# The last output tile: x1 + b2 through TensorE, the bank read in place, the store in halves

## The chip, the cores and the metric

The kernel runs on the 8 cores of one Trainium2 chip. Each core works on 2 of the 16 sequences and exchanges nothing with the others. The metric is the device time in microseconds of the slowest core.

## What is computed

One post-norm transformer layer on x of 16 x 512 x 256, fp32. Cut to what matters:

```python
x1  = layernorm(x + attention(x))              # linear attention, 16 heads
h   = relu(x1 @ q(W1).T + b1)                  # q(): ternary weights -1, 0, 1
out = layernorm(x1 + h @ q(W2).T + b2)         # over the 256 channels, eps 1e-5
```

The last line is where the change lies. W2 maps 1024 hidden channels back to 256.

## The kernel before, in words

A core has NB = 2 sequences ("batches" b) of 512 tokens, each cut in NJ = 4 tiles j of 128 tokens on the partitions and D = 256 channels. The program is written out by hand, one instruction list for each engine, with semaphores between them.

- The first FFN product leaves the hidden layer as `h_hi` and `h_lo`, two fp32r parts whose sum is h, in NF = 8 chunks of 128 channels. The ReLU chunks are made by ScalarE and GpSimd (even chunks) and VectorE (odd ones).
- `x1` lies in `xs[b]` (128 x 4 x 256, fp32). `x1_plus_b2` (L736) adds b2 to it by an accumulating transfer of GpSimd's queue, one for each batch; its arrival is `s_x1b2[b]`. `x1_hi[b]` and `x1_lo[b]` hold x1 transposed, as input of the first FFN product; those of batch 0 are not read any more once that product is done for batch 0.
- `ffn2(b, j)` (L358) is the second product on TensorE: 8 chunks x 2 parts = 16 matmuls of 256 columns into one PSUM bank `F2[j]`. The eight calls come last in TensorE's list, batch 0 first. All matmuls are issued from the helper `mm`, so they carry L241. For j = 0 there is a wait inside the loop for each of the 8 chunks.
- `residual2(b, j)` (L651) on VectorE adds the bank to `xs[b]` (L655), takes bn_stats (L657) and bn_aggr (L659). `rstd_2` (L770) on GpSimd makes the reciprocal root by a power (L772), and `mean_shift2` (L774) the shift (L777).
- `normalise2(b, j)` (L491) on ScalarE writes the result of seven tiles in place. The last tile, (1,3), is normalised by VectorE instead, in `normalise_last` (L661, L665).
- SyncE stores batch 0 in one piece of 512 KB (L229) and batch 1 tile by tile, 128 KB each (L235), and waits for all stores at the end.

The functions that the diff touches and their callers:

Of the kernel before, what the change touches and what calls it, by code (L numbers as in the profile page):

```python
# [7 lines left out]
F32 = mybir.dt.float32  # L8
F32R = mybir.dt.float32r
ALU = mybir.AluOpType  # L10
# [3 lines left out]
P = 128  # L14
# [9 lines left out]
def attention_ffn_block(nc, x, lead, x_rest, lead_second, bqk, x_second, w1_t, w2_t, wvo_t, consts, bo_b2, out):  # L24

    NB, S, D = x.shape
    F = w1_t.shape[2]
    HD = D // HEADS
    NJ = S // P
    ND = D // P  # L30
    NF = F // P
# [3 lines left out]
    with ExitStack() as ctx:  # L35
# [3 lines left out]
        def per_batch(name, shape, dt=F32):  # L39
            return [sb(f"{name}{b}", shape, dt) for b in range(NB)]  # L40

        def sem(name):
            return ctx.enter_context(nc.semaphore(name))
# [14 lines left out]
        ident = const_cols[:, 0:P]  # L58
# [14 lines left out]
        xs = per_batch("xs", [P, NJ, D])  # L73
# [7 lines left out]
        x1_hi = per_batch("x1_hi", [P, ND, S], F32R)  # L81
        x1_lo = per_batch("x1_lo", [P, ND, S], F32R)
        h_hi = per_batch("h_hi", [P, NF, S], F32R)
        h_lo = per_batch("h_lo", [P, NF, S], F32R)
# [5 lines left out]
        st2 = [stats[:, (NB + b) * NJ:(NB + b + 1) * NJ, :] for b in range(NB)]  # L90
# [3 lines left out]
        mv2 = per_batch("mv2", [P, NJ, 2])  # L94
        rstd2 = per_batch("rstd2", [P, NJ])
# [5 lines left out]
        qk_sum = sb("qk_sum", [P, NJ, D])  # L101
        h_full = qk_pre

        ps = ctx.enter_context(nc.psum_tensor("ps", [P, 8, 512], F32))

        WARM = 6
# [9 lines left out]
        F2 = (0, 1, 6, 7)  # L116
# [8 lines left out]
        s_x1b2 = [sem(f"s_x1b2{b}") for b in range(NB)]  # L125
        s_out = sem("s_out")
# [39 lines left out]
        f1_done = sem("f1_done")  # L166
# [7 lines left out]
        r2_done = sem("r2_done")  # L174
        st2_done = sem("st2_done")
# [2 lines left out]
        shift2_done = sem("shift2_done")  # L178
        res_ready = sem("res_ready")
        last_ready = sem("last_ready")  # L180

        def heads(ap):
            return ap.rearrange("p (h e) -> p h e", e=HD)
# [7 lines left out]
        def unbiased(f):  # L191

            return f % 2

        def chunks_before(b, f):

            return NF // 2 * b + f // 2

        def w_part(w, i, half):

            if i == 0:
                return w[:, :, half * F // 2:(half + 1) * F // 2]
            return w[:, half * NF // 2:(half + 1) * NF // 2, :]

        block = ctx.enter_context(nc.Block())

        @block.sync
        def _(sp):
            def load(dst, src, signal):
                sp.dma_start(dst, src).then_inc(signal, 16)  # L210

            load(lead_sb[:, 0, 0:CUT], lead, s_lead[0])
            load(lead_sb[:, 0, CUT:], x_rest, s_x_rest)
            load(lead_sb[:, 1, :], lead_second, s_lead[1])
            load(bqk_rows[:, :], bqk, s_w["bqk"])
            load(xt_second[:, :, :], x_second, s_xt_second)
            load(w1[:, 0, :], w1_t[:, 0, :], s_w["w1_0"])
            load(w1[:, 1, :], w1_t[:, 1, :], s_w["w1_1"])
            load(xs[0][:, :, :], x[0].rearrange("(p j) c -> p j c", j=NJ), s_x[0])
            load(const_cols[:, :], consts, s_w["consts"])  # L220
            load(xs[1][:, :, :], x[1].rearrange("(p j) c -> p j c", j=NJ), s_x[1])
            load(wvo[:, :, :, :], wvo_t, s_w["wvo"])
            for half in range(2):
                rows = slice(half * NF // 2, (half + 1) * NF // 2)
                load(w2[:, rows, :], w2_t[:, rows, :], s_w[f"w2_{half}"])
            load(bo_b2_rows[:, :, :], bo_b2, s_w["bo_b2"])

            sp.wait_ge(res_ready, NJ)
            sp.dma_start(out[0].rearrange("(p j) c -> p j c", j=NJ), xs[0][:, :, :]).then_inc(s_out, 16)  # L229
            for j in range(NJ):  # L230
                if j < NJ - 1:
                    sp.wait_ge(res_ready, NJ + j + 1)
                else:
                    sp.wait_ge(last_ready, 1)
                sp.dma_start(out[1].rearrange("(p j) c -> p j c", j=NJ)[:, j, :], xs[1][:, j, :]).then_inc(s_out, 16)  # L235
            sp.wait_ge(s_out, 16 * (1 + NJ))

        @block.tensor
        def _(pe):
            def mm(dst, lhs, rhs, start, stop):  # L240
                return nc.tensor.matmul(dst, lhs, rhs, start=start, stop=stop)  # L241
# [116 lines left out]
            def ffn2(b, j):  # L358
                if b == 0:
                    if j == 0:  # L360
                        pe.wait_ge(b2_ready, 1)
                    pe.wait_ge(x1lo_ready, ND * NB)
                else:
                    pe.wait_ge(r2_done, j + 1)
                for f in range(NF):
                    if j == 0:
                        pe.wait_ge(hlo_ready[unbiased(f)], chunks_before(b, f) + 1)
                    for part in (h_hi, h_lo):
                        last = mm(ps[:, F2[j], 0:D], part[b][:, f, j * P:(j + 1) * P], w2q[:, f, :],
                                  f == 0 and part is h_hi, f == NF - 1 and part is h_lo)  # L370
                last.then_inc(f2_done, 1)

            pe.wait_ge(const_set, 1)
# [43 lines left out]
            for b in range(NB):  # L417
                for j in range(NJ):
                    ffn2(b, j)

        @block.scalar
        def _(act):
# [12 lines left out]
            def w_round(i, half):  # L435

                w = (w1, w2)[i]
                act.wait_ge(w_inverse, i + 1)
                act.wait_ge(const_set, 3)
                nc.scalar.activation(w_part(w, i, half), w_part(w, i, half), ACT.Identity, scale=w_inv[:, i:i + 1],  # L440
                                     bias=rounder[:, 0:1]).then_inc(w_rounded, 1)
# [38 lines left out]
            def hidden(b, f):  # L480

                n = NF * b + f
                i = chunks_before(b, f)
                act.wait_ge(f1_done, n + 1)
                bank, bias = ps[:, F1[n % NH], :], b1_col[:, f:f + 1]
                nc.scalar.activation(h_hi[b][:, f, :], bank, ACT.Relu, bias=bias)  # L486
                if i >= NH:
                    act.wait_ge(hlo_ready[0], i - NH + 1)
                nc.scalar.activation(h_full[:, i % NH, :], bank, ACT.Relu, bias=bias).then_inc(h_ready, 1)  # L489

            def normalise2(b, j):  # L491

                act.wait_ge(shift2_done, NJ * b + j + 1)
                nc.scalar.activation(xs[b][:, j, :], xs[b][:, j, :], ACT.Identity, scale=rstd2[b][:, j:j + 1],  # L494
                                     bias=shift2[b][:, j:j + 1]).then_inc(res_ready, 1)
# [31 lines left out]
            w_clip(1, 1)  # L527
            for f in range(0, NF, 2):
                hidden(1, f)
            for j in range(NJ):  # L530
                normalise2(0, j)
            for j in range(NJ - 1):
                normalise2(1, j)

        @block.vector
        def _(dve):
# [114 lines left out]
            def residual2(b, j):  # L651
                n = NJ * b + j
                dve.wait_ge(s_x1b2[b], 16)
                dve.wait_ge(f2_done, n + 1)
                nc.vector.tensor_tensor(xs[b][:, j, :], ps[:, F2[j], 0:D], xs[b][:, j, :], ALU.add).then_inc(r2_done, 1)  # L655
                dve.wait_ge(r2_done, n + 1)
                nc.vector.bn_stats(st2[b][:, j, 0:6], xs[b][:, j, :]).then_inc(st2_done, 1)  # L657
                dve.wait_ge(st2_done, n + 1)
                nc.vector.bn_aggr(mv2[b][:, j, :], st2[b][:, j, :]).then_inc(mv2_done, 1)  # L659

            def normalise_last():  # L661

                b, j = NB - 1, NJ - 1
                dve.wait_ge(rstd2_done, NB * NJ)
                nc.vector.tensor_scalar(xs[b][:, j, :], xs[b][:, j, :], mv2[b][:, j, 0:1], rstd2[b][:, j:j + 1],  # L665
                                        ALU.subtract, ALU.mult).then_inc(last_ready, 1)

            dve.wait_ge(s_w["bqk"], 16)
# [44 lines left out]
        def _(pool):  # L713
# [56 lines left out]
            def rstd_2(b, j):  # L770
                pool.wait_ge(mv2_done, NJ * b + j + 1)
                nc.gpsimd.tensor_tensor(rstd2[b][:, j:j + 1], mv2[b][:, j, 1:2], minus_half[:, 0:1], ALU.pow).then_inc(rstd2_done, 1)  # L772

            def mean_shift2(b, j):  # L774

                pool.wait_ge(rstd2_done, NJ * b + j + 1)
                nc.gpsimd.tensor_scalar(shift2[b][:, j:j + 1], mv2[b][:, j, 0:1], rstd2[b][:, j:j + 1], -1.0,  # L777
                                        ALU.mult, ALU.mult).then_inc(shift2_done, 1)
# [38 lines left out]
            for b in range(NB):  # L817
                for j in range(NJ):
                    rstd_2(b, j)
                    if (b, j) != (NB - 1, NJ - 1):  # L820
                        mean_shift2(b, j)


# [39 lines left out]
```

## Time and profile before

| | us |
|---|---|
| median of 3 runs | 79.78 |
| lowest, highest of them | 79.73, 89.68 |
| profiled execution, slowest core | 79.69 |
| its span on core 3, first to last instruction | 77.9 |
| spans of the eight cores | 77.0 to 77.9 |
| TensorE busy in the span | 72.0 (92%) |
| VectorE, ScalarE, GpSimd busy | 54.5, 41.0, 40.5 |

All rows are of core 3, the slowest of the profiled execution, whose granted TensorE clock is 1.000 in the mean. Times in rows are microseconds from the start of the span, unless marked ns. PE is TensorE, DVE VectorE, ACT ScalarE, POOL GpSimd, SP SyncE; a q behind the name is the engine's sequencer, which issues waits and transfers. The difference between 79.69 and 77.9 is what lies around the span. One of the three runs, 89.68, was a disturbed one.

### The profile page before, as it was taken

The numbers are of one execution on the slowest core, as the hardware profiler recorded it, in microseconds if no ns is written. First come the engines' busy times: TensorE is split into PE (matmuls) and PEld (weight loads), VectorE is DVE, ScalarE is ACT, GpSimd is POOL, SyncE is SP. The second block draws the span as 40 slices with busy tenths as digits, with TensorE's granted clock in tenths as the row PEclk, the third lists the DMA queues.
The fourth block names the chain that finished last, engine by engine and source line by source line (L and its number), as shares of the span: only waits on it lengthen the run. The fifth ranks groups of instructions, "written<-read, shape, count | busy, mean of one in ns | idle before, by whom it ended". The sixth has DMA issues, their size and how long they took to land.

```text
span 77.9 us, 1106 instructions; the slowest of 8 cores (77.0 to 77.9 us)
## 1 busy us (share of the span) xinstructions
PE 72.0 (92%) x376; PEld 57.3 (74%) x376; DVE 54.5 (70%) x115; ACT 41.0 (53%) x62; POOL 40.5 (52%) x58
## 2 busy tenths in 40 slices
PE   4999999999999999999999999999999999999600
PEld 4963444443787699989698888888889999999500
DVE  0000069999889979999889999998778096666540
ACT  6000002344499999996929598999274004433320
POOL 3000007899999905214453197560099998544420
PEclk9999999999999999999999999999999999999999
DMA  0799999999930079690000000000009991017211
GB/s 2 251 287 266 366 269 279 300 307 217 311 147 0 0 111 158 104 171 3 4 0 0 0 0 0 8 4 0 0 10 171 166 172 23 8 61 272 71 67 67
DMA packets 4854, 9.07 MB, mean 116 GB/s; under 512 B 368, under 2 KB 3184, under 8 KB 4848
## 3 DMA queue, kind: packets, MB, share of 16 engines
q1 hardware_dynamic: 2736, 6.90, 29.0%
q0 software_dynamic: 2112, 2.10, 18.7%
q8 instruction: 3, 0.05, 0.3%
q14 instruction: 3, 0.02, 0.1%
HBM read 5.85 MB, written 1.05 MB: 89 GB/s over the span
## 4 chain that ended last, share of the span: by engine, by line
PE 69%; POOL 11%; issue 7%; DVE 7%; ACT 2%; POOLq 1%; DVEq 0%
PE ps L241 65%; POOL k_tok L726 6%; POOL qk_pre L716 4%; DVE qk_max L546 3%; DVE qk_pre L541 2%; PE ps L321 2%; PE ps L291 2%; ACT q_t L466 1%; POOLq L35 1%; POOL rstd L772 1%; DVE stats L657 1%; DVE xs L655 1%; DVE xs L665 1%; ACT m L461 0%; POOL shift L777 0%
## 5 line engine op out<-in xcount | busy, mean ns | idle before, releaser
L716 POOL TENSOR_TENSOR qk_pre<-qk_pre,qk_max 128x512 f32<-128x512 f32 x8 | 9.4, 1182 | 11.3 <-DVE qk_max L546 11.3
L241 PE MATMUL ps<-w2q,h_hi 128*128 128x256 f32 x64 | 14.6, 276 | 0.0
L241 PE MATMUL ps<-w2q,h_lo 128*128 128x256 f32 x64 | 14.6, 276 | 0.0
L426 ACT ACTIVATE qk_exp<-qk_pre 128x512 f32<-128x512 f32 x8 | 5.1, 632 | 15.9 <-POOL qk_pre L716 15.7
L541 DVE TENSOR_TENSOR qk_pre<-ps,bqk_rows 128x512 f32<-128x512 f32 x8 | 5.5, 683 | 10.5 <-PE ps L241 10.4
L749 POOL TENSOR_TENSOR h_lo<-qk_pre,h_hi 128x512 fp32r<-128x512 f32 x8 | 11.2, 1811 | 1.9 <-ACT qk_pre L489 1.9
L241 PEld LDWEIGHTS ps<-w2q,h_hi 128*128 128x128 f32 x64 | 12.0, 188 | 0.0
L241 PEld LDWEIGHTS ps<-w2q,h_lo 128*128 128x128 f32 x64 | 12.0, 188 | 0.0
L494 ACT ACTIVATE xs<-xs,shift,rstd 128x256 f32<-128x256 f32 x7 | 4.2, 604 | 11.0 <-POOL shift L777 11.0
L241 PE MATMUL ps<-x_hi,w1q 128*128 128x512 f32 x32 | 9.9, 400 | 0.0
L241 PE MATMUL ps<-x_lo,w1q 128*128 128x512 f32 x32 | 9.6, 391 | 0.0
L241 PE MATMUL ps<-lead_sb 128*128 128x512 f32 x16 | 8.3, 678 | 0.0
L241 PE MATMUL ps<-m,q_t 128*128 128x256 f32 x32 | 7.5, 382 | 0.1
L241 PE MATMUL ps<-qk_exp,xs 128*128 128x256 f32 x32 | 7.4, 382 | 0.0
L486 ACT ACTIVATE h_hi<-ps,const_cols 128x512 fp32r<-128x512 f32 x8 | 5.5, 691 | 3.2 <-PE ps L241 3.1
L772 POOL TENSOR_TENSOR rstd<-mv,minus_half 128x1 f32<-128x1 f32 x8 | 5.0, 621 | 4.3 <-DVE mv L659 4.3
L655 DVE TENSOR_TENSOR xs<-ps,xs 128x256 f32<-128x256 f32 x8 | 3.4, 420 | 5.4 <-PE ps L241 3.5
L241 PE MATMUL ps<-lead_sb,xt_second 128*128 128x512 f32 x16 | 7.0, 592 | 0.0
L241 PEld LDWEIGHTS ps<-x_lo,w1q 128*128 128x128 f32 x32 | 6.0, 188 | 1.3
L641 DVE TENSOR_SCALAR h_hi<-ps,b_neg 128x512 fp32r<-128x512 f32 x8 | 5.9, 743 | 1.4 <-PE ps L241 1.4
L241 PEld LDWEIGHTS ps<-m,q_t 128*128 128x128 f32 x32 | 5.8, 190 | 1.2 <-ACT m L461 0.5
L241 PEld LDWEIGHTS ps<-qk_exp,xs 128*128 128x128 f32 x32 | 5.9, 190 | 1.1 <-ACT qk_exp L426 0.3
(76 smaller groups left out, 131.6 us busy)
## 6 DMA issues: line engine op xcount, KB each, us to landing
w<-w_t SPq DMA_DIRECT2D x4, 512.0 KB, 12.5
xs<-bo_b_rows POOLq DMA_DIRECT2D x4, 512.0 KB, 5.7
xs<-x SPq DMA_DIRECT2D x2, 512.0 KB, 11.9
lead_sb<-lead_second SPq DMA_DIRECT2D x1, 512.0 KB, 5.8
xt_second<-x_second SPq DMA_DIRECT2D x1, 512.0 KB, 7.2
wvo<-wvo_t SPq DMA_DIRECT2D x1, 512.0 KB, 13.1
out<-xs SPq DMA_DIRECT2D x1, 512.0 KB, 2.7
out<-xs SPq DMA_DIRECT2D x4, 128.0 KB, 1.8
```

The costliest lines, as they stand in the source:

```text
L241: return nc.tensor.matmul(dst, lhs, rhs, start=start, stop=stop)
L426: nc.scalar.activation(qk_exp[b][:, j, :], qk_pre[:, j, :], ACT.Exp).then_inc(exp_done, 1)
L486: nc.scalar.activation(h_hi[b][:, f, :], bank, ACT.Relu, bias=bias)
L494: nc.scalar.activation(xs[b][:, j, :], xs[b][:, j, :], ACT.Identity, scale=rstd2[b][:, j:j + 1], bias=shift2[b][:, j:j + 1]).then_inc(res_ ...
L541: nc.vector.tensor_tensor(qk_pre[:, j, :], ps[:, QK[b][j], :], bqk_rows[:, :], ALU.add).then_inc(qk_added, 1)
L546: nc.vector.tensor_reduce(qk_max[:, j, :], heads(qk_pre[:, j, :]), AX_X, ALU.max).then_inc(qk_maxed, 1)
L641: nc.vector.tensor_scalar(h_hi[b][:, f, :], bank, low, None, ALU.max).then_inc(hhi_kept, 1)
L655: nc.vector.tensor_tensor(xs[b][:, j, :], ps[:, F2[j], 0:D], xs[b][:, j, :], ALU.add).then_inc(r2_done, 1)
L716: nc.gpsimd.tensor_tensor(heads(qk_pre[:, j, :]), heads(qk_pre[:, j, :]), qk_max[:, j, :].unsqueeze(2).to_broadcast([P, 2 * HEADS, HD]), A ...
L726: nc.gpsimd.tensor_tensor(k_tok[b][:, :], before, qk_exp[b][:, j, D:2 * D], ALU.add).then_inc(k_tok_ready, 1)
L749: nc.gpsimd.tensor_tensor(h_lo[b][:, f, :], h_full[:, i % NH, :], h_hi[b][:, f, :].bitcast(F32), ALU.subtract).then_inc(hlo_ready[0], 1)
L772: nc.gpsimd.tensor_tensor(rstd2[b][:, j:j + 1], mv2[b][:, j, 1:2], minus_half[:, 0:1], ALU.pow).then_inc(rstd2_done, 1)
```

## The change

For the last tile alone, (b, j) = (1, 3):

1. TensorE's group in the bank gets two more matmuls ahead of the 16: identity times `last_hi` and identity times `last_lo`, two fp32r parts of `xs[1][:, 3, :]` (x1 + b2). So the bank holds the whole sum.
2. The parts are made in advance. ScalarE copies the identity and then the high part, after its last hidden chunk and ahead of its normalisations; GpSimd subtracts to get the low part, behind its shift of tile (0,2). They lie in the freed space of `x1_hi[0]` and `x1_lo[0]`. Three new semaphores are waited on by TensorE, one of them also by VectorE.
3. VectorE leaves out the addition; bn_stats and the normalisation read the bank.
4. The 128 KB of the tile leave as two transfers of 64 partitions, one issued by SyncE, one by ScalarE.

```diff
+        last_hi = x1_hi[0][:, 0, 0:D]
+        last_lo = x1_lo[0][:, 0, 0:D]
+        ident_r = x1_hi[0][:, 1, 0:P]
@@ SyncE
-            for j in range(NJ):
-                if j < NJ - 1:
-                    sp.wait_ge(res_ready, NJ + j + 1)
-                else:
-                    sp.wait_ge(last_ready, 1)
+            for j in range(NJ - 1):
+                sp.wait_ge(res_ready, NJ + j + 1)
                 sp.dma_start(out[1].rearrange("(p j) c -> p j c", j=NJ)[:, j, :], xs[1][:, j, :]).then_inc(s_out, 16)
-            sp.wait_ge(s_out, 16 * (1 + NJ))
+            sp.wait_ge(last_ready, 1)
+            sp.dma_start(last_rows[0:P // 2, :], xs[1][0:P // 2, NJ - 1, :]).then_inc(s_out, 16)
+            sp.wait_ge(s_out, 16 * (2 + NJ))
@@ TensorE, ffn2(b, j)
+                last_tile = (b, j) == (NB - 1, NJ - 1)
+                if last_tile:
+                    pe.wait_ge(ident_kept, 1)
+                    pe.wait_ge(last_hi_kept, 1)
+                    pe.wait_ge(last_lo_kept, 1)
+                    mm(ps[:, F2[j], 0:D], ident_r, last_hi, True, False)
+                    mm(ps[:, F2[j], 0:D], ident_r, last_lo, False, False)
-                                  f == 0 and part is h_hi, f == NF - 1 and part is h_lo)
+                                  f == 0 and part is h_hi and not last_tile, f == NF - 1 and part is h_lo)
@@ ScalarE, behind the last hidden(1, f)
+            act.wait_ge(f1_done, NF)
+            nc.scalar.copy(ident_r, ident).then_inc(ident_kept, 1)
+            act.wait_ge(s_x1b2[1], 16)
+            nc.scalar.copy(last_hi, xs[1][:, NJ - 1, :]).then_inc(last_hi_kept, 1)
             for j in range(NJ):
                 normalise2(0, j)
             for j in range(NJ - 1):
                 normalise2(1, j)
+            act.wait_ge(last_ready, 1)
+            act.dma_start(last_rows[P // 2:P, :], xs[1][P // 2:P, NJ - 1, :]).then_inc(s_out, 16)
@@ VectorE, residual2(b, j) and normalise_last
+                if n == NB * NJ - 1:
+                    nc.vector.bn_stats(st2[b][:, j, 0:6], ps[:, F2[j], 0:D]).then_inc(st2_done, 1)
+                else:
                     (addition and bn_stats as before)
+                dve.wait_ge(last_lo_kept, 1)
-                nc.vector.tensor_scalar(xs[b][:, j, :], xs[b][:, j, :], mv2[b][:, j, 0:1], rstd2[b][:, j:j + 1],
+                nc.vector.tensor_scalar(xs[b][:, j, :], ps[:, F2[j], 0:D], mv2[b][:, j, 0:1], rstd2[b][:, j:j + 1],
@@ GpSimd
+            def last_low():
+                pool.wait_ge(last_hi_kept, 1)
+                nc.gpsimd.tensor_tensor(last_lo, xs[1][:, NJ - 1, :], last_hi.bitcast(F32), ALU.subtract).then_inc(last_lo_kept, 1)
                     rstd_2(b, j)
                     if (b, j) != (NB - 1, NJ - 1):
                         mean_shift2(b, j)
+                    if (b, j) == (0, 2):
+                        last_low()
```

## Rows read from the trace of the kernel before

**Rows 1.** The chain that ended last: start, duration, engine, what, line.
```profile
48.66 22.88 PE ps L241 x160
...
71.57 0.02 DVEq L654
...
71.64 0.43 DVE xs L655
```

**Rows 2.** Timeline of the last tile: start, duration, engine, line, operation.
```profile
73.45 0.42 DVE L655 TENSOR_TENSOR xs<-ps,xs 128x256 f32<-128x256 f32 x1 [0.70 <-PE ps L241]
...
73.91 0.43 DVE L657 BATCH_NORM_STATS2 stats<-xs 128x6 f32<-128x256 f32 x1
74.37 0.20 DVE L659 BATCH_NORM_AGGREGATE mv<-stats 128x2 f32<-128x9 f32 x1
74.65 0.55 POOL L772 TENSOR_TENSOR rstd<-mv,minus_half 128x1 f32<-128x1 f32 x1 [0.90 <-DVE mv L659]
75.23 0.41 DVE L665 TENSOR_SCALAR xs<-xs,mv,rstd 128x256 f32<-128x256 f32 x1 [0.67 <-POOL rstd L772]
75.67 0.33 SPq L235 DMA_DIRECT2D out<-xs  x1
```

**Rows 3.** Timeline of VectorE: its starts on tiles (0,3), (1,0), (1,1).
```profile
66.19 0.42 DVE L655 TENSOR_TENSOR xs<-ps,xs 128x256 f32<-128x256 f32 x1 [0.70 <-PE ps L241]
...
68.01 0.42 DVE L655 TENSOR_TENSOR xs<-ps,xs 128x256 f32<-128x256 f32 x1 [0.69 <-PE ps L241]
...
69.82 0.42 DVE L655 TENSOR_TENSOR xs<-ps,xs 128x256 f32<-128x256 f32 x1 [0.69 <-PE ps L241]
```

**Rows 4.** Groups by line and shape, whole span: count, busy us, mean ns of one.
```profile
L641 DVE TENSOR_SCALAR h_hi<-ps,b_neg 128x512 fp32r<-128x512 f32 x8 | 5.9, 743 | 1.4 <-PE ps L241 1.4
...
L541 DVE TENSOR_TENSOR qk_pre<-ps,bqk_rows 128x512 f32<-128x512 f32 x8 | 5.5, 683 | 10.5 <-PE ps L241 10.4
...
L575 DVE TENSOR_TENSOR qk_exp<-qk_exp,rden 128x256 f32<-128x256 f32 x8 | 2.9, 422 | 0.0
...
L726 POOL TENSOR_TENSOR k_tok<-qk_exp 128x256 f32<-128x256 f32 x2 | 1.5, 732 | 0.0
...
L461 ACT COPY m<-ps 128x256 f32<-128x256 f32 x4 | 1.4, 392 | 0.0
...
L567 DVE TENSOR_SCALAR den<-den 128x64 f32<-128x64 f32 x2 | 0.6, 280 | 0.1
...
L665 DVE TENSOR_SCALAR xs<-xs,mv,rstd 128x256 f32<-128x256 f32 x1 | 0.4, 412 | 0.7 <-POOL rstd L772 0.7
```

**Rows 5.** Timeline of ScalarE: its last hidden chunk, first and third normalisation.
```profile
58.52 0.68 ACT L489 ACTIVATE qk_pre<-ps,const_cols 128x512 f32<-128x512 f32 x1
65.02 0.60 ACT L494 ACTIVATE xs<-xs,shift,rstd 128x256 f32<-128x256 f32 x1 [5.82 <-POOL shift L777]
...
66.77 0.60 ACT L494 ACTIVATE xs<-xs,shift,rstd 128x256 f32<-128x256 f32 x1 [0.26 <-POOL shift L777]
```

**Rows 6.** The two transfers that add b2: first, last start; time to landing.
```profile
L739 POOL DMA_DIRECT2D xs<-bo_b_rows x2: 1352/1578/1803, 56.4 to 57.3; - x2
...
DMA to landing us min/median/max: 5.9/6.9/8.0
```

**Rows 7.** Timeline of GpSimd: shift of tile (0,2), power of tile (0,3).
```profile
66.47 0.26 POOL L777 TENSOR_SCALAR shift<-mv,rstd 128x1 f32<-128x1 f32 x1
67.40 0.55 POOL L772 TENSOR_TENSOR rstd<-mv,minus_half 128x1 f32<-128x1 f32 x1 [0.66 <-DVE mv L659]
```

**Rows 8.** Transfers by tensor, whole span: KB each, median us from issue to landing.
```profile
out<-xs SPq DMA_DIRECT2D x1, 512.0 KB, 2.7
out<-xs SPq DMA_DIRECT2D x4, 128.0 KB, 1.8
lead_sb<-lead SPq DMA_DIRECT2D x1, 384.0 KB, 3.8
```

**Rows 9.** Timeline of SyncE at the start: a load's issue on a filled queue.
```profile
4.83 0.73 SPq L210 DMA_DIRECT2D const_cols<-consts  x1
```

More of the change, by code:

```diff
@@ L180, in attention_ffn_block @@
         last_ready = sem("last_ready")
+        ident_kept = sem("ident_kept")
+        last_hi_kept = sem("last_hi_kept")
+        last_lo_kept = sem("last_lo_kept")
         def heads(ap):
@@ L203, in w_part @@
             return w[:, half * NF // 2:(half + 1) * NF // 2, :]
+        last_rows = out[1].rearrange("(p j) c -> p j c", j=NJ)[:, NJ - 1, :]
         block = ctx.enter_context(nc.Block())
@@ L654, in residual2 @@
                 dve.wait_ge(f2_done, n + 1)
-                nc.vector.tensor_tensor(xs[b][:, j, :], ps[:, F2[j], 0:D], xs[b][:, j, :], ALU.add).then_inc(r2_done, 1)
-                dve.wait_ge(r2_done, n + 1)
-                nc.vector.bn_stats(st2[b][:, j, 0:6], xs[b][:, j, :]).then_inc(st2_done, 1)
+                if n == NB * NJ - 1:
+                    nc.vector.bn_stats(st2[b][:, j, 0:6], ps[:, F2[j], 0:D]).then_inc(st2_done, 1)
+                else:
+                    nc.vector.tensor_tensor(xs[b][:, j, :], ps[:, F2[j], 0:D], xs[b][:, j, :], ALU.add).then_inc(r2_done, 1)
+                    dve.wait_ge(r2_done, n + 1)
+                    nc.vector.bn_stats(st2[b][:, j, 0:6], xs[b][:, j, :]).then_inc(st2_done, 1)
                 dve.wait_ge(st2_done, n + 1)
```

## The prediction

> **What bounds the kernel now.** I read the chain of work that ended last first. From 48.66 us on it is one block of TensorE, 160 matmuls without a gap, and behind it the vector work of an output tile [rows 1]. So TensorE sets the time up to the last product of the second FFN matrix, and a serial tail sets what follows. The chain's tail goes through tile (1,2); the tail of the last tile, (1,3), is read better from the timeline [rows 2]: VectorE adds x1 + b2 out of SBUF to the bank (73.45, 0.42 us), bn_stats (73.91), bn_aggr (74.37), GpSimd's power (74.65, 0.55 us), VectorE's normalisation (75.23, 0.41 us), SyncE's transfer (issue at 75.67). That transfer lands 1.8 us after its issue [rows 8], at 77.5, and the span ends at 77.9. No engine has anything else to do in this tail: each start-to-start distance in it is time of the kernel. The period of a tile on TensorE is read where VectorE starts on each: 66.19, 68.01, 69.82 [rows 3], 1.81 us for 16 matmuls, 0.113 us each.
>
> **Part 1, two more products on the path.** Weights of 128x128, 256 columns moved, the same kinds as the 16: 2 x 0.113 = +0.23 us. They sit in front of the tile's 16, on an engine that is never idle there, so all of it moves the end. Bounds: +0.23 from the tile period, and +0.29 from the mean of the whole block, 22.88 / 160 = 0.143 us [rows 1], which holds wider matmuls; I take 0.23, the price of their neighbours. The three new waits stand ahead of them on TensorE, and the whole last tile is queued behind. If their semaphores are already up they cost next to nothing: tile (1,0) has eight waits more than tile (1,1), inside its loop, and its period is 1.82 against 1.81 us [rows 3]. So 0 to 0.01.
>
> **Are the operands there in time?** TensorE's block up to tile (1,2) ends at 48.66 + 22.88 = 71.54, and VectorE starts on that tile 0.1 later [rows 1]; tile (1,3) occupies TensorE from about 71.5 on. The identity and the high part are ScalarE's, put behind its last hidden activation, which ends at 59.2 [rows 5]. The identity copy fits into its idle time (first normalisation at 65.02, each 0.60). The copy of x1 + b2 must wait for the second accumulating transfer: issued at 57.3, 8.0 us to landing, so 65.3 [rows 6]. The copy takes 0.39 us (its nearest row is a copy of 128x256 out of a bank [rows 4]), up to 65.7. That wait is new on ScalarE, and the seven second normalisations are queued behind it: the first goes from 65.02 to 65.7, the second follows at 66.3, the third, due at 66.77, at 66.9 at the latest. SyncE's store of batch 0 waits for the fourth, a longer period behind, and doesn't see this. GpSimd's subtraction comes behind the shift that ends at 66.73 [rows 7]; 128x256 takes it 0.73 us [rows 4], to 67.5. The next power there was due at 67.40, so it and the fourth normalisation slip by 0.1 us, the 512 KB store too, and no later tile feels it: the next statistics come 1.8 us behind. The low part is ready near 67.5, about 4 us ahead of its use. Cost nothing; if that cover were gone, every us beyond it would be a us of the kernel.
>
> **Part 2, the addition leaves VectorE.** Statistics start where the addition started: 73.91 - 73.45 = -0.46 us [rows 2]. The addition also wrote the tile back for the last time; nothing else reads it.
>
> **Part 3, bn_stats from the bank.** No row shows it. A two-source VectorE operation of 128x256 takes 0.42 us with one source in the bank [rows 2] and 0.42 us with both in SBUF [rows 4]. By that the price is 0, and I take 0. The other end is the surcharge of a bank read with a column operand, 0.743 - 0.683 = +0.06 us at 128x512 [rows 4]; below nothing I leave 0.02.
>
> **Part 4, the normalisation from the bank.** In SBUF it takes 0.41 us. The same operation with a column operand from a bank takes 0.743 us at 128x512 [rows 4]; 256 elements fewer are 0.683 - 0.42 = 0.26 us less, so 0.48 us: +0.07. Lower end 0, by the additions. Upper end: the same operation in SBUF grows by only (0.412 - 0.280) / 192 = 0.69 ns an element between 64 and 256 elements [rows 4]; taking 256 elements off the 0.743 at that slope leaves 0.57, +0.15. I take +0.07.
> The two SBUF rows hint at more than one element in a cycle there (0.69 ns against 1.03 ns of the bank rows). The Trainium skill ("VectorE: DVE Perf Modes", "Why PSUM operands drop a tier") says that fp32 single-source operations run at two elements a cycle from SBUF and at one from PSUM, and its table of errata-adjusted costs adds 62 cycles of fixed cost for a PSUM source: an estimate from the page is 0.13 + 0.06 = +0.20 us for the normalisation and +0.06 for the statistics, which would bring the sum to about 79.7.
>
> **Part 5, one wait more on VectorE** in front of the normalisation. With two waits the distance from the end of TensorE's part to VectorE's start holds a separate wait instruction, 71.57 to 71.64 [rows 1]; with one, power to normalisation is 75.20 to 75.23, 0.03 us [rows 2]. I take +0.04, between 0 and 0.07.
>
> **Part 6, the store in halves.** 128 KB take 1.8 us, 512 KB 2.7 us [rows 8]: 0.3 us for each 128 KB, the rest is fixed. Both halves together move the same bytes at the same time, so at most half of 0.3 can go, and only if each queue's preparation is the limit; at least nothing. I take -0.06. ScalarE's last work is the normalisation of tile (1,2), a period of 1.81 us ahead of the last tile, so its issue starts with SyncE's. Its price there isn't shown, as ScalarE issues nothing in this kernel. The bounds for an issue are 0.33 us of the store and 0.73 us of a load behind a full queue, both SyncE's [rows 8, 9]; I take SyncE's 0.33. The first transfer on a queue has one row, SyncE's very first: 384 KB in 3.8 us, where a store of that size would take 1.8 + 2 x 0.3 = 2.4; +1.4 us is the far end, though that row is a load.
> The Trainium skill ("DMA: Bandwidth & Descriptors", "Issuing engines are not separate DMA queues") holds that transfers from several issuers run on the same engines and that only issue time is saved. By that this part is 0 and the time 0.06 us later than I say.
>
> **Sum.** +0.23 - 0.46 + 0 + 0.07 + 0.04 = -0.12 us at the issue (75.67 becomes 75.55), -0.06 in the transfer: -0.18 us. The profiled execution took 79.69 us (span 77.9 and 1.8 around it), so 79.51. It lies 0.09 us under the median of the runs, 79.78; against the median the same difference gives 79.60. I predict 79.55. A measurement of this kernel tells some 2% (1.6 us) from no change, nine times this effect: it will read as "same".
>
> **Rivals.**
> *The bank costs VectorE what the addition saved.* Prices at their upper ends: +0.06 and +0.15 instead of 0 and +0.07. Then 0.23 - 0.46 + 0.06 + 0.15 + 0.04 = +0.02, less 0.06 for the transfer: 79.65. For it: the slopes above. Against it: the addition, which doesn't see its bank source. This is also where the skill's rule ends (79.7).
> *ScalarE's queue is the slower one.* The kernel ends with the later half. It is a queue's first transfer and another engine's issue. The price is +0.4 us by the issue that took 0.73, +1.4 by the first load: 79.9 to 80.9. It decides from the point where ScalarE's half lands over 1.8 + 0.18 = 2.0 us after its issue; then the change is slower than before. For it: that queue is cold, nothing before it has used it. Against it: the stores of a tile, SyncE's four, land in 1.8 us in the median [rows 8], with little in it that depends on the issuer. This is the case on the other side.
> *The halves gain more than I say*, the full 0.15 us, and the wait nothing: 79.4.
> *The change doesn't do what it says:* an operand is late and TensorE stands before the last tile. Some 4 us of cover speak against it; if all were gone plus 0.5 us, 80.1.
>
> **Chances.** Forecast (79.4 to 79.6 us) 0.46; bank reads dearer 0.2; ScalarE's queue 0.2, most of it at its near end; larger gain 0.12; operands late 0.02. The range, 79.25 to 80.1, leaves out the far end of the queue's case and a gain that goes beyond all lower ends together. Only the far end of the queue's case, with something on top, leaves the 2% band: slower 0.03; faster by over 2% would need 1.6 us out of a tail whose removed piece is 0.46: 0.01.
>
> **What the profile of the changed kernel would show.** TensorE: 18 matmuls in the last tile and no idle time before it, VectorE's start 0.23 us later than now. VectorE: bn_stats 0.43 us, normalisation 0.48 us; stores issued near 75.55 on two queues, both landed in 1.7 to 1.8 us. ScalarE: first normalisation near 65.7, on time by the third. I would be wrong if bn_stats or the normalisation were over 0.5 or 0.57 us, if ScalarE's half landed over 0.1 us behind SyncE's, or if TensorE idled near 71.5.

## The result, and the profile after

The changed kernel is slower: ratio 1.006 to the kernel before, 95% interval 1.0042 to 1.0077, so +0.48 us on 79.78 (0.34 to 0.61). That is small, inside the 2% that the prediction gives for telling a change, but the interval leaves out 1. The profiled execution took 80.16 us against 79.69 (span 78.4 us on core 4). More than half of the changed kernel's runs were disturbed ones with a lower TensorE clock, as were some of the kernel before; the ratio leaves them out on both sides, and its undisturbed runs lie between 79.73 and 80.41 us. The prediction was 79.55 with a range of 79.25 to 80.1; 79.78 x 1.006 = 80.26 lies above it, and on the other side of the kernel before.

The timeline of the changed kernel, core 4: start, duration, engine, line, operation. The first block is the making of the operands, the second the last tile. The operands carry the name of the space that they lie in: `x_hi` is the identity and the high part, `x_lo` the low part.

```profile
65.16 0.41 ACT L550 CAST x_hi<-xs 128x256 fp32r<-128x256 f32 x1 [5.72 <-DMA xs<-bo_b_rows]
...
65.47 1.09 ACT L511 ACTIVATE xs<-xs,shift,rstd 128x256 f32<-128x256 f32 x2
...
66.73 0.74 POOL L804 TENSOR_TENSOR x_lo<-xs,x_hi 128x256 fp32r<-128x256 f32 x1
66.81 0.60 ACT L511 ACTIVATE xs<-xs,shift,rstd 128x256 f32<-128x256 f32 x1 [0.25 <-POOL shift L809]
...
71.31 0.28 PE L250 MATMUL ps<-w2q,h_lo 128*128 128x256 f32 x1
71.42 0.28 PE L250 MATMUL ps<-x_hi 128*128 128x256 f32 x1
71.54 0.27 PE L250 MATMUL ps<-x_lo,x_hi 128*128 128x256 f32 x1
71.66 0.28 PE L250 MATMUL ps<-w2q,h_hi 128*128 128x256 f32 x1
...
73.42 0.28 PE L250 MATMUL ps<-w2q,h_lo 128*128 128x256 f32 x1
...
73.81 0.43 DVE L679 BATCH_NORM_STATS2 stats<-ps 128x6 f32<-128x256 f32 x1 [1.00 <-PE ps L250]
...
74.27 0.20 DVE L685 BATCH_NORM_AGGREGATE mv<-stats 128x2 f32<-128x9 f32 x1
...
74.55 0.55 POOL L800 TENSOR_TENSOR rstd<-mv,minus_half 128x1 f32<-128x1 f32 x1 [0.75 <-DVE mv L685]
75.14 0.54 DVE L693 TENSOR_SCALAR xs<-ps,mv,rstd 128x256 f32<-128x256 f32 x1 [0.67 <-POOL rstd L800]
75.71 0.52 SPq L244 DMA_DIRECT2D out<-xs  x1
75.71 0.55 ACTq L556 DMA_DIRECT2D out<-xs  x1
```

Its stores from 70 us on, KB each and median us from issue to landing, beside [rows 8]:

```profile
out<-xs SPq DMA_DIRECT2D x3, 128.0 KB, 1.9
out<-xs SPq DMA_DIRECT2D x1, 64.0 KB, 2.0
out<-xs ACTq DMA_DIRECT2D x1, 64.0 KB, 2.3
```

Its chain of waits passes TensorE's block and VectorE on tile (1,2) as [rows 1] does:

```profile
48.68 22.92 PE ps L250 x160
...
71.63 0.02 DVEq L677
...
71.69 0.44 DVE xs L681
```

Up to tile (1,2) the two kernels run 0.05 us apart. From there the tail can be cut into three distances, which I use for every run: (a) from VectorE's start on tile (1,2) to its start on (1,3), TensorE's part; (b) from there to the start of the last normalisation; (c) from there to the end of the span. All three are of the slowest core here. Before, (a) is 73.45 - 71.64 = 1.81, (b) 1.78, (c) 77.9 - 75.23 = 2.67 [rows 1, 2]. After, (a) is 73.81 - 71.69 = 2.12, (b) 1.33, (c) 78.4 - 75.14 = 3.26. The sum of the changes is +0.31 - 0.45 + 0.59 = +0.45 us. Inside (c) the normalisation takes 0.13 us more (0.54 for 0.41), and the store the rest: its issues take 0.52 and 0.55 us for 0.33 [rows 2], and ScalarE's half lands at 78.0, 2.3 us behind its issue, for 1.8. Without the store's 0.46 the three distances would add up to -0.01 us; the experiments test that.

### The profile page after: what moved, and what is told of

It reads as the page before. It is cut to its first block, busy times and chain, and to the rows that moved or that the text cites. A ratio compares the mean times of both kernels' runs of the same rounds, so it can differ in the third digit from the quotient of the medians.

```text
span 78.4 us, 1116 instructions; the slowest of 8 cores (76.9 to 78.4 us)
## 1 busy us (share of the span) xinstructions
PE 72.4 (92%) x378; PEld 57.6 (73%) x378; DVE 54.2 (69%) x114; ACT 41.3 (53%) x64; POOL 41.2 (53%) x59
## 4 chain that ended last, share of the span: by engine, by line
PE 68%; POOL 11%; DVE 7%; issue 7%; ACT 2%; POOLq 1%; DVEq 0%
PE ps L250 64%; POOL k_tok L754 5%; POOL qk_pre L744 4%; DVE qk_max L569 3%; DVE qk_pre L564 2%; PE ps L330 2%; PE ps L300 2%; ACT q_t L483 1%; POOLq L35 1%; POOL rstd L800 1%; DVE xs L693 1%; DVE stats L683 1%; DVE xs L681 1%; ACT m L478 0%; POOL shift L809 0%
## 5 line engine op out<-in xcount | busy, mean ns | idle before, releaser
L250 PEld LDWEIGHTS ps<-x_hi,w1q 128*128 128x128 f32 x32 | 5.9, 189 | 1.1
```

## The experiments

Medians over the eight cores of each profiled execution, us. "One store" means the changed kernel with its last tile stored whole by SyncE.

| run | edit | (a) | (b) | (c) | ratio to before, interval |
|---|---|---|---|---|---|
| | kernel before | 1.81 | 1.78 | 2.67 | |
| | changed kernel | 2.11 | 1.33 | 3.25 | 1.006 (1.0042 to 1.0077) |
| e1 | one store | 2.40* | 1.33 | 2.81 | 0.998 (0.9957 to 1.0005) |
| e2 | before, store in halves | 2.14* | 1.78 | 3.15 | 1.0024 (1.0000 to 1.0048) |
| e3 | both halves on SyncE | 2.40* | 1.33 | 3.56 | 1.0062 (1.0036 to 1.0089) |
| e4 | ScalarE's queue used before | 2.40* | 1.33 | 3.24 | 1.0038 (1.0012 to 1.0064) |
| e5 | whole store by ScalarE | 2.11 | 1.33 | 2.84 | none |
| e6 | one store, waits a tile earlier | 2.11 | 1.33 | 2.79 | none |
| e7 | one store, no products | 1.81 | 1.33 | 2.80 | none |
| e8 | one store, copy in the gap | 2.11 | 1.40 | 2.72 | none |
| e9 | one store, two ordinary products | 2.04 | 1.33 | 2.83 | 0.9989 (0.9963 to 1.0014) |
| e10 | one store, products last | 2.05 | 1.33 | 2.84 | 1.0007 (0.9986 to 1.0028) |
| e11 | halves by columns | 2.11 | 1.33 | 2.96 | 1.0036 (1.0015 to 1.0056) |
| e12 | e8 with waits turned round | 2.11 | 1.33 | 2.69 | 0.9991 (0.9973 to 1.0009) |
| e13 | cuts away from the end | 2.11 | 1.33 | 3.34 | none, one run of 80.13 us |
| e14 | all that helps | 2.04 | 1.33 | 2.68 | 0.9949 (0.9917 to 0.9980) |
| e15 | before, waits turned round | 1.81 | 1.79 | 2.69 | 1.0000 (0.9974 to 1.0026) |

(*) The executions of e1 to e4 had a mean granted clock of 0.82 to 0.84 on all cores (0.81 in the last tiles, between the levels of 1.2 and 2.4 GHz), and so had those of the kernel before that their ratios are taken to (89.8 us). A matmul came every 0.133 us instead of 0.113, so (a) is longer for both kernels: 2.14 for 16 matmuls (e2), 2.40 for 18. (b) and (c) didn't change with that clock: (b) is 1.78 in e2 as before, (c) 2.81 in e1 for 2.79 to 2.84 in e6, e7, e9 and e10, 3.24 in e4 for 3.25. For e5 to e8 there is no ratio; they are read from their traces alone, whose last tiles ran at a granted clock of 1.00 in every one.

### The store in halves

**e1, one store.**
```diff
-            sp.dma_start(last_rows[0:P // 2, :], xs[1][0:P // 2, NJ - 1, :]).then_inc(s_out, 16)
+            sp.dma_start(last_rows, xs[1][:, NJ - 1, :]).then_inc(s_out, 16)
@@ ScalarE
-            act.wait_ge(last_ready, 1)
-            act.dma_start(last_rows[P // 2:P, :], xs[1][P // 2:P, NJ - 1, :]).then_inc(s_out, 16)
```


> The changed kernel with the last tile stored in one piece of 128 KB by SyncE; all else stays. Theory A (the store in halves is the loss: later half lands 2.3 us after its issue against 1.8, the rest of the change nets -0.02 us): issue 0.33 us, landing 1.8, about 0.5 us less than the changed kernel, ratio to the kernel before 0.999 to 1.000. Theory B (the loss lies in TensorE's and VectorE's part, the slow landing is an accident of this execution): ratio stays near 1.006.

The issue of the last store (ns), and the median landing of SyncE's four of this size, core 7:

```profile
L244 SPq DMA_DIRECT2D out<-xs x1: 332/332/332, 85.7 to 85.7; - x1
out<-xs SPq DMA_DIRECT2D x4, 128.0 KB, 1.8
```

The issue was back at 0.33 us, the landing at 1.8, (c) fell from 3.25 to 2.81: 0.44 us. Theory A holds in direction and size. The ratio, 0.998 at the lower clock, fits it too, but its interval can't tell a gain from none.

**e2, the kernel before with the same two halves.** The edit is that of the change, on SyncE and ScalarE alone.

> The kernel before with nothing but the last store cut into halves of 64 partitions on SyncE and ScalarE. Theory A: SyncE's issue 0.52, ScalarE's 0.55 us, landings 2.0 and 2.3, +0.5 us, ratio 1.006. Theory B: both land in 1.8 or less, ratio 1.000 or under.

```profile
out<-xs SPq DMA_DIRECT2D x1, 64.0 KB, 2.1
out<-xs ACTq DMA_DIRECT2D x1, 64.0 KB, 2.3
```

Issues 0.53 and 0.55, landings 2.1 and 2.3, (c) from 2.67 to 3.15: +0.48 us in the trace, with (b) as before. The timed ratio, 1.0024, points the same way but is smaller than expected; its interval ends at 1.0048 (0.43 us of 89.8). The medians behind it, 90.20 and 89.84 us, are 0.36 apart.

**e3, both halves on SyncE.**
```diff
             sp.dma_start(last_rows[0:P // 2, :], xs[1][0:P // 2, NJ - 1, :]).then_inc(s_out, 16)
+            sp.dma_start(last_rows[P // 2:P, :], xs[1][P // 2:P, NJ - 1, :]).then_inc(s_out, 16)
@@ ScalarE
-            act.wait_ge(last_ready, 1)
-            act.dma_start(last_rows[P // 2:P, :], xs[1][P // 2:P, NJ - 1, :]).then_inc(s_out, 16)
```


> The changed kernel with both halves issued by SyncE, one behind the other. It tells why an issue of a half takes 0.52 us. If the shape does it (64 partitions), both issues take 0.52 here, and the second half lands about 0.5 us behind the first, at 1.04 + 1.5 = 2.55 us behind the first issue: ratio about 1.009. If two engines issuing at the same moment hinder each other, both take about 0.33 here and the second lands at 0.33 + 0.05 + 1.8 = 2.2 us: ratio about 1.004.

Stores by line, duration of the issue in ns (min, median, max), start:

```profile
L241 SPq DMA_DIRECT2D out<-xs x3: 332/332/344, 79.7 to 84.0; - x3
L238 SPq DMA_DIRECT2D out<-xs x1: 347/347/347, 77.6 to 77.6; - x1
L244 SPq DMA_DIRECT2D out<-xs x1: 525/525/525, 85.5 to 85.5; - x1
L245 SPq DMA_DIRECT2D out<-xs x1: 572/572/572, 86.1 to 86.1; - x1
```

The first half is issued with nothing beside it and takes 525 ns, where 128 partitions take 332 (and 347 for the four times larger store). So the long issue comes with the half itself, not with two engines issuing together. The second follows at its end, and both land 2.0 us behind their own issue, so the second lands 2.6 us behind the first issue, as the shape's theory had it (2.55). The ratio came out at 1.0062, between the two that were expected.

**e4, ScalarE's queue used before.** ScalarE also stores tile (1,1) whole, right after its own normalisation of it; SyncE no longer does.
```diff
+                if j == 1:
+                    act.wait_ge(res_ready, NJ + j + 1)
+                    act.dma_start(out[1].rearrange("(p j) c -> p j c", j=NJ)[:, j, :], xs[1][:, j, :]).then_inc(s_out, 16)
```


> The changed kernel in which ScalarE also stores tile (1,1) whole, so its last half is not the first transfer on its queue. If the first use of the queue costs the 0.25 us between the halves' landings, tile (1,1)'s store lands 0.2 to 0.3 us later than SyncE's 1.8, and both last halves land at 2.0 to 2.1: ratio about 1.003. If ScalarE's queue is slower each time, nothing changes: 2.3 us again, ratio 1.006.

The early store on that queue landed in 2.0 us in the median of the cores (1.9 to 2.1), where SyncE's took 1.9, the last half in 2.3 again, (c) 3.24 for 3.25. The queue's first use is not the cause. The ratio came out lower than expected, 1.0038, as e2's did on the same chip.

**e5, the whole tile by ScalarE.** SyncE's last store is left away and ScalarE's covers all 128 partitions.

> The changed kernel with the last tile stored whole, all 128 KB, by ScalarE alone. In the run with tile (1,1) stored whole by ScalarE that issue took 0.38 us. If ScalarE's queue is the slower one whatever it carries, landing is 0.2 to 0.3 us behind the 1.8 of SyncE's whole store: 2.0 to 2.1, ratio 1.001. If only halves are slow, landing is 1.8 and the ratio that of the one-store run, 0.998.

Its stores from 75 us on, landings:

```profile
out<-xs SPq DMA_DIRECT2D x2, 128.0 KB, 1.9
out<-xs ACTq DMA_DIRECT2D x1, 128.0 KB, 1.9
```

Issue 0.37 us, landing 1.9, (c) 2.84 against 2.79 to 2.84 of the runs in which SyncE stores the whole tile from a bank-reading normalisation (e6, e7, e9, e10). ScalarE as issuer costs nothing that shows at the end, first use included.

**e11, halves by columns.** 128 partitions x 128 columns on each queue.
```diff
-            sp.dma_start(last_rows[0:P // 2, :], xs[1][0:P // 2, NJ - 1, :]).then_inc(s_out, 16)
+            sp.dma_start(last_rows[:, 0:D // 2], xs[1][:, NJ - 1, 0:D // 2]).then_inc(s_out, 16)
@@ ScalarE
-            act.dma_start(last_rows[P // 2:P, :], xs[1][P // 2:P, NJ - 1, :]).then_inc(s_out, 16)
+            act.dma_start(last_rows[:, D // 2:], xs[1][:, NJ - 1, D // 2:]).then_inc(s_out, 16)
```


> The changed kernel, but the halves are cut by columns: 128 partitions x 128 columns (512 B rows) on each queue. Theory A (a store of 64 partitions is slow to issue by its shape, 0.52 to 0.57 us): issues at 0.33 and 0.38 us here, landings 1.8 to 2.0. Theory B (any store that is one of two at the same moment is slow): issues of 0.5 us and more and a landing of 2.3 as in the changed kernel.

The issues by line, and the landings, of this run:

```profile
L244 SPq DMA_DIRECT2D out<-xs x1: 332/332/332, 75.7 to 75.7; - x1
L556 ACTq DMA_DIRECT2D out<-xs x1: 369/369/369, 75.7 to 75.7; - x1
```
```profile
out<-xs SPq DMA_DIRECT2D x1, 64.0 KB, 1.7
out<-xs ACTq DMA_DIRECT2D x1, 64.0 KB, 2.0
```

Both issues are short again: the cut across partitions made them long. But the kernel waits for the later half, ScalarE's at 2.0, so even this cut doesn't beat one store (2.96 against 2.8). SyncE's half alone gained the 0.1 us that I had hoped for.

**e13, cuts away from the end.**
```diff
+            sp.dma_start(rows0[0:P // 4, :], xs[1][0:P // 4, 0, :]).then_inc(s_out, 16)
+            sp.dma_start(rows0[P // 4:P, :], xs[1][P // 4:P, 0, :]).then_inc(s_out, 16)
@@ ScalarE, behind its normalisation of tile (1,1)
+                    act.dma_start(out[1].rearrange("(p j) c -> p j c", j=NJ)[P // 2:P, j, :], xs[1][P // 2:P, j, :]).then_inc(s_out, 16)
```


> The changed kernel with the last tile stored whole by SyncE, and earlier stores of batch 1 cut by partitions, away from the end: SyncE stores tile (1,0) as 32 and 96 partitions, ScalarE the upper 64 partitions of tile (1,1) with no second store beside it; SyncE's lower 64 of it come at the very end, so the time itself says nothing. Theory A (fewer than 128 partitions make an issue slow): 0.5 us and more for 32, 96 and 64. Theory B (only the cut at 64 does): 0.33 for 32 and 96. For ScalarE's half: if it lands 2.3 us behind its issue also when alone, ScalarE's half is slow by itself; if 2.0 to 2.1, the 2.3 of the changed kernel came from the half beside it.

The diff shows the added stores; SyncE's lower 64 partitions of tile (1,1) go out behind the whole last tile, which is why (c) is 3.34 here.

Issues by line (L241 is 32 partitions, L242 96, L562 ScalarE's 64, L248 the whole 128, L249 SyncE's 64), then ScalarE's half by landing:

```profile
L241 SPq DMA_DIRECT2D out<-xs x1: 357/357/357, 70.7 to 70.7; - x1
L242 SPq DMA_DIRECT2D out<-xs x1: 418/418/418, 71.1 to 71.1; - x1
L562 ACTq DMA_DIRECT2D out<-xs x1: 540/540/540, 72.5 to 72.5; - x1
...
L248 SPq DMA_DIRECT2D out<-xs x1: 350/350/350, 75.6 to 75.6; - x1
L249 SPq DMA_DIRECT2D out<-xs x1: 529/529/529, 76.0 to 76.0; - x1
```
```profile
out<-xs ACTq DMA_DIRECT2D x1, 64.0 KB, 2.0
```

Theory A falls: 32 partitions are cheap (357 ns), 96 a little dearer (418), 64 the dearest (529 to 540). B holds nearly. And ScalarE's half lands 2.0 us behind its issue when alone, against 2.3 with SyncE's half beside it (changed kernel, e2, e4).

So the store's loss has two parts: about 0.2 us because a half of 64 partitions is issued longer (0.52 to 0.55 us) and lands later even alone (2.0), and about 0.25 us because two halves sent at one moment make ScalarE's land late.

The DMA packets in the traces, on all eight cores, show where both parts arise. From the start of the issue to the first packet of the tile's data it took 0.78 to 0.84 us for a whole tile by SyncE (e1) and 1.10 to 1.18 for SyncE's 64 partitions (changed kernel, e2, e4); for ScalarE's 64 it took 1.14 to 1.20 alone (e13) and 1.40 to 1.47 with SyncE's beside them. From the first packet to the end of the last it took 0.52 to 0.60 us for a whole tile and 0.41 to 0.58 for a half. So both losses lie ahead of the first packet, and the moving of the bytes, the only thing that halves shorten, had some 0.1 us to give.

### TensorE's part

**e6, the waits a tile earlier.** The three waits stand ahead of tile (1,2).

> One store by SyncE; TensorE's three new waits stand ahead of tile (1,2) instead of (1,3). In the changed kernel the last tile's matmuls come every 0.117 us instead of 0.113, so 18 of them cost 0.30 us more than 16 did, not 0.23. Theory A (the waits make TensorE's instruction stream lose its lead): the last tile's pitch is back at 0.113, 0.07 us less than the one-store run, ratio 0.997. Theory B (the products themselves or the bank do it): the pitch stays 0.117 and the ratio 0.998.

(a) stayed at 2.11: theory B.

**e7, no products.** The two products and the waits are gone, so x1 + b2 is missing from the last tile.

> One store by SyncE, without the two identity products and the three waits on TensorE: x1 + b2 isn't added to the last tile. It prices the products. Theory A (0.30 us in the changed kernel): 0.30 us under the one-store run, ratio 0.995, pitch 0.113. The rival (they cost only the 0.23 us of two neighbours): ratio 0.9955 and an unchanged pitch of 0.117 in the last tile.

VectorE's starts on tiles (1,2) and (1,3), core 3:

```profile
75.22 0.42 DVE L675 TENSOR_TENSOR xs<-ps,xs 128x256 f32<-128x256 f32 x1 [0.70 <-PE ps L250]
...
77.04 0.43 DVE L673 BATCH_NORM_STATS2 stats<-ps 128x6 f32<-128x256 f32 x1 [0.70 <-PE ps L250]
```

(a) is back at 1.81 (1.82 in these lines): the products cost 0.30 us, theory A. Here bn_stats reads the bank for 0.43 us and (b) is 1.33, so neither depends on them.

**e9, two ordinary products.** Two more products of chunk 0 in place of the identity's, without the three waits (which e6 found free) and without x1 + b2.

> One store by SyncE. In place of the two identity products stand two more ordinary ones (chunk 0's high part twice again), without the three waits; x1 + b2 is left out of the last tile. At full clock the last 16 matmuls take 1.88 us with the identity products, 1.81 without any. Theory A (the two products' operands or the waits ahead of them slow what follows): 1.81 us here. Theory B (18 matmuls in the tile are enough, the instruction stream cannot keep the pace of 0.113): 1.88 us here too.

(a) is 2.04: 18 matmuls at the pace of the others, +0.23, theory A. So the 0.07 us more are neither the number of matmuls nor the longer group in the bank.

**e10, products last.** The waits and the two products stand behind the 16.

> One store by SyncE; the three waits and the two identity products stand behind the 16 matmuls of the last tile instead of ahead of them. Theory A (the products slow what follows them): the 16 take 1.81 us, the two 0.23 more, 0.07 us less in all than with the products first. Theory B (the tile's instruction stream as such): the slow pitch of 0.117 stays in the 16.

TensorE, core 1, from the second matmul of the last tile to its end:

```profile
71.04 0.28 PE L250 MATMUL ps<-w2q,h_hi 128*128 128x256 f32 x1
71.16 0.28 PE L250 MATMUL ps<-w2q,h_lo 128*128 128x256 f32 x1
...
72.63 0.28 PE L250 MATMUL ps<-w2q,h_hi 128*128 128x256 f32 x1
72.74 0.28 PE L250 MATMUL ps<-w2q,h_lo 128*128 128x256 f32 x1
72.86 0.28 PE L250 MATMUL ps<-x_hi 128*128 128x256 f32 x1
72.97 0.27 PE L250 MATMUL ps<-x_lo,x_hi 128*128 128x256 f32 x1
```

The pace is 0.113 throughout (71.04 to 72.97 is 17 steps) and (a) 2.05. With the products first, the 17 steps from 71.42 to 73.42 took 2.00 us, 0.118 each. Theory A: what follows the identity products is slowed, the products themselves are not. The time can't show 0.07 us, which is 0.0009 of it. In the profiled execution two of the eight cores, the slowest among them, had stores that landed 0.4 to 0.5 us late, with (c) at 3.2 and 3.3 there.

### VectorE's part

**e8, copy in the gap.**
```diff
+                dve.wait_ge(last_lo_kept, 1)
+                nc.vector.tensor_copy(xs[b][:, j, :], ps[:, F2[j], 0:D]).then_inc(last_in_sbuf, 1)
+                dve.wait_ge(last_in_sbuf, 1)
                 dve.wait_ge(rstd2_done, NB * NJ)
-                dve.wait_ge(last_lo_kept, 1)
-                nc.vector.tensor_scalar(xs[b][:, j, :], ps[:, F2[j], 0:D], mv2[b][:, j, 0:1], rstd2[b][:, j:j + 1],
+                nc.vector.tensor_scalar(xs[b][:, j, :], xs[b][:, j, :], mv2[b][:, j, 0:1], rstd2[b][:, j:j + 1],
```


> One store by SyncE; while VectorE waits 0.67 us for GpSimd's power it copies the bank to SBUF, and normalises from SBUF. Theory A (a bank source costs the normalisation 0.13 us, 0.54 against 0.41): normalisation 0.41, the copy of about 0.4 us hidden in the idle time, 0.13 us under the one-store run, ratio 0.9965. The rival (the 0.13 us are something else, such as a shared port): 0.54 stays, ratio 0.998 or above.

```profile
77.56 0.38 DVE L690 COPY xs<-ps 128x256 f32<-128x256 f32 x1
...
77.72 0.55 POOL L800 TENSOR_TENSOR rstd<-mv,minus_half 128x1 f32<-128x1 f32 x1 [0.75 <-DVE mv L684]
78.38 0.41 DVE L693 TENSOR_SCALAR xs<-xs,mv,rstd 128x256 f32<-128x256 f32 x1 [0.44 <-POOL rstd L800]
```

(Core 0.) The normalisation took 0.41 us again and the copy cost nothing: theory A. But it starts 0.11 us after the power's end (78.27), in the changed kernel 0.04 (75.10 to 75.14), so (b) is 0.07 longer and half the gain is lost.

**e12, waits turned round.**
```diff
-                dve.wait_ge(last_in_sbuf, 1)
                 dve.wait_ge(rstd2_done, NB * NJ)
+                dve.wait_ge(last_in_sbuf, 1)
@@ residual2
-                dve.wait_ge(s_x1b2[b], 16)
                 dve.wait_ge(f2_done, n + 1)
+                dve.wait_ge(s_x1b2[b], 16)
```


> The run with the copy in the idle time, with VectorE's two pairs of waits turned round: the late semaphore first, the one that is long up second (f2_done ahead of s_x1b2, GpSimd's power ahead of the copy's own). With the late one second, power's end to normalisation took 0.11 us in the run with the copy; with it first, 0.04 in the changed kernel. Theory A (the order does it): 0.04, so the issue of the store 0.07 us earlier, at 2.16 us behind the last matmul's start, and VectorE's statistics 0.03 to 0.07 earlier too; ratio to before 0.995 to 0.997. Theory B (the copy in SBUF just ahead does it): 0.11 stays, issue at 2.23.

```profile
74.34 0.38 DVE L690 COPY xs<-ps 128x256 f32<-128x256 f32 x1
...
74.51 0.55 POOL L800 TENSOR_TENSOR rstd<-mv,minus_half 128x1 f32<-128x1 f32 x1 [0.75 <-DVE mv L684]
75.09 0.41 DVE L693 TENSOR_SCALAR xs<-xs,mv,rstd 128x256 f32<-128x256 f32 x1 [0.37 <-POOL rstd L800]
75.53 0.33 SPq L245 DMA_DIRECT2D out<-xs  x1
```

(Core 7.) Power's end, 75.06, to normalisation: 0.03 us. The store is issued 2.09 us behind the last matmul's start, 0.14 less than in e8: theory A, twice over, as VectorE's first start came 0.07 earlier too (0.32 behind the last matmul's start for 0.39). Of the time I had expected 0.995 to 0.997, and 0.9991 came out, with an interval that begins at 0.9973: that expectation missed. It built on the 0.998 of e1, while the distances of this run, -0.20 us in all against the kernel before, make 0.9975.

**e15, the kernel before with its waits turned round.** The residual's part of e12's edit alone.

> The kernel before with nothing but the two waits of each second residual turned round (f2_done first, s_x1b2 second). If the order alone gives 0.07 us between the last matmul's start and VectorE's (0.32 for 0.39), the last tile's addition starts 0.07 us earlier: -0.07 us, ratio 0.999. If the gain needed the statistics to read the bank, 0.39 stays and the ratio is 1.000.

The trace shows 0.32 for 0.39 us between the last matmul's start and VectorE's on every core; the time, 1.0000 with 0.0026 either way, can't tell 0.07 us.

**e14, all that helps.** e12 with e10's order of products.

> All that the runs point to: one store by SyncE, the identity products behind the 16 matmuls, the copy in VectorE's idle time, the late semaphore first in both pairs of waits. From the traces: +0.23 for the products, -0.45 for the addition, -0.07 for the waits ahead of the statistics, 0 in the normalisation, 0 in the store: -0.29 us, ratio 0.9964. The rival: the order of the waits helped the execution that was profiled and not the kernel, ratio 0.998.

```profile
73.64 0.43 DVE L680 BATCH_NORM_STATS2 stats<-ps 128x6 f32<-128x256 f32 x1 [0.93 <-PE ps L251]
...
74.97 0.41 DVE L695 TENSOR_SCALAR xs<-xs,mv,rstd 128x256 f32<-128x256 f32 x1 [0.37 <-POOL rstd L802]
75.41 0.33 SPq L245 DMA_DIRECT2D out<-xs  x1
```

(Core 2; core 3, the slowest of this execution at 79.6 us, had the same three distances and lost its time ahead of them.) Ratio 0.9949, interval 0.9917 to 0.9980: faster than the kernel before, and than the changed one. The medians behind it are 79.47 and 79.72 us. The sum, -0.29 us, is 0.9964 and inside; the rival's 0.998 is at its edge.

## Why the prediction was wrong

- **The step that failed** is part 6. It took -0.06 us for the store, "I take SyncE's 0.33" for the issue, and (c) without the normalisation's 0.13 grew by 0.44 to 0.45. An issue of 64 partitions takes 0.52 us on SyncE and 0.55 on ScalarE. Both halves together sent ScalarE's landing from 2.0 to 2.3. With the whole store in place of the halves the loss was gone (e1), and the same halves brought it into the kernel before (e2). I had read the 0.3 us between 128 and 512 KB as time that halves could share; the rows held no store on fewer than 128 partitions and no two stores at once, and my zero for a loss from the shape rested on nothing. The packets put the sharing at some 0.1 us and the loss ahead of them at 0.3 us for SyncE's half and 0.6 for ScalarE's. One of the signs of being wrong that the prediction named came: ScalarE's half landed 0.3 us behind SyncE's.
- **The rival of ScalarE's queue** had the point of decision right (it said 2.0 us; 2.3 came), and its span of 79.9 to 80.9 holds the measured 80.26. It was right in number, not in mechanism: that queue in use before changed nothing (e4), and it stored a whole tile as fast as SyncE to 0.1 us (e5). SyncE pays for halves as well (e3).
- **The rule on issuers** of the Trainium skill ("DMA: Bandwidth & Descriptors", "Issuing engines are not separate DMA queues"), that a second one saves issue time alone, makes part 6 nothing; measured is +0.44 us against one whole store. Against both halves on SyncE (e3) the second issuer did save time, 0.32 us of (c) (3.56 and, at the same clock, 3.24 in e4), less than the 0.57 us of the second issue.
- **Part 1**, the products: +0.30 measured (e7), 0.23 forecast, 0.29 the upper bound given, which came from wider matmuls and is near by accident. The missing 0.07 is the slower pace of what follows them; +0.23 is right for ordinary ones (e9) or last ones (e10). The waits were free, as said (e6).
- **Operands in time**: right. The high part came at 65.16 to 65.57, the low one was ready at 67.47 (forecast 67.5), the third normalisation began at 66.81, and TensorE had no gap at 71.42.
- **Part 2**: -0.45 in (b), forecast -0.46. **Part 3**: bn_stats 0.43 us from the bank, surcharge 0, as taken.
- **Part 4**: +0.13, forecast +0.07, upper end 0.15. My bank row had one column operand and my short SBUF row none, where the normalisation has two; and as it was measured at 256 elements alone, no run splits the 0.13 us into a part for each element and a fixed one. The Trainium skill ("VectorE: DVE Perf Modes", "Why PSUM operands drop a tier") has a halving of the pace for a bank source, by an estimate from the page 0.13 us for 256 elements; the trace agrees to 0.01. With the 62 further cycles of the page's table of errata-adjusted costs (0.06 us) it would be 0.20 here and +0.06 for bn_stats; the traces show 0.13 and 0, and they decide.
- **Part 5**: +0.01 in place of +0.04; the late semaphore stood first in this pair, and only the other order costs 0.07 (e8, e12).

Without part 6 the terms measured give +0.30 - 0.45 + 0.13 = -0.02 us, where I had -0.12. In number that is the rival in which the bank reads cost what the addition saved (+0.02), but by other terms: bn_stats paid nothing, and the products paid 0.07 more than either of us had.

What stays open: why two products with the identity as weights slow the 16 behind them by 0.004 us each, when the same two behind them, or two ordinary ones ahead, don't; at the lower clock of e1 the effect is absent ((a) is 2.40, 18 steps of 0.133). Whether the operands' place in SBUF or their kind does it wasn't tried. Open too is why an issue of 64 partitions is the dearest of 32, 64, 96 and 128, and why of two stores at one moment it is ScalarE's that waits for its first packet; that they are so is shown. No run issued the second half a little later than the first.

## What to carry to other kernels

Don't cut a store at the very end unless a trace shows both pieces issued and landed: the kernel waits for the later one, and here each way of halving lost 0.12 to 0.75 us against one store. When an operation is moved to read a bank, price it by the same operation on a bank, and look for idle time of the same engine in which a copy to SBUF brings the fast rate back. Of two semaphores ahead of a VectorE instruction on the path, wait first on the one that comes last; here that was worth 0.07 us.

## What the runs showed of the hardware

- The issue of an fp32 store of 256 columns took 0.33 to 0.35 us for 128 partitions, 0.36 for 32, 0.42 for 96 and 0.52 to 0.59 for 64 on SyncE; on ScalarE 0.37 for 128 and 0.54 to 0.55 for 64.
- Two halves issued at one moment: ScalarE's landed 0.25 to 0.3 us behind SyncE's, cut by partitions (2.3 and 2.0 to 2.1) or by columns (2.0 and 1.7 to 1.8); ScalarE's 64 partitions alone took 2.0. The lateness lies ahead of the first packet (1.40 to 1.47 us behind the issue for 1.14 to 1.20 alone).
- VectorE with a semaphore that is long up waited on first and the late one second starts 0.07 us later than the other way round (0.11 for 0.03 to 0.04 us; 0.39 for 0.32).
- VectorE's fp32 normalisation of 128x256 took 0.54 us from a bank and 0.41 from SBUF, bn_stats 0.43 from either, a copy out of the bank 0.38.
- Now and then the stores of two neighbouring cores land 0.4 to 0.5 us late, whole ones (e8, e10) and halves by columns (e11) alike. There the time between the last packet and the end is what grew, from 0.83 to 0.90 us to 1.28 to 1.42 in e8 and e10. It hides changes of this size in a slowest-core time.
